# A graph layer on one core: natural edge order, one attribute transfer per chunk, a later flag read, a projection in bands

**Profiler page.** How to read it: one execution, slowest core, us unless ns; L and a number is a source line. 1 busy time by engine, 2 the same in 40 slices (tenths; PEclk the granted TensorE clock), 3 DMA queues, 4 the chain that set the end, 5 groups by cost and what they waited for, 6 DMA issues and landing times.

```text
span 329.2 us, 12166 instructions
## 1 busy us (share of the span) xinstructions
PE 297.7 (90%) x4295; PEld 279.4 (85%) x4295; DVE 250.6 (76%) x381; ACT 219.4 (67%) x879; POOL 212.2 (64%) x226
## 2 busy tenths in 40 slices
PE   0599577999999999999999999999999999979991
PEld 0499466999999999999999999999988999869970
DVE  2849385898888989898898888898887888848300
ACT  3658963877797769776976688668856896575000
POOL 8167774577767777776776777777777777670000
PEclk9999797999999999999999999999999999979855
DMA  7288777578677887886777678878777778750001
GB/s 174 73 212 194 184 170 168 129 176 188 165 186 166 185 183 165 183 187 163 184 175 183 178 169 181 191 167 179 174 185 183 167 181 173 188 117 3 2 0 30
DMA packets 135083, 51.54 MB, mean 157 GB/s; under 512 B 124411, under 2 KB 128027, under 8 KB 135065
## 3 DMA queue, kind: packets, MB, share of 16 engines
q1 hardware_dynamic: 128386, 49.43, 60.3%
q0 software_dynamic: 6528, 1.68, 6.6%
q10 hardware_dynamic: 150, 0.20, 0.2%
HBM read 50.04 MB, written 0.82 MB: 154 GB/s over the span
## 4 chain that ended last, share of the span: by engine, by line
SPq 52%; PE 23%; issue 14%; DVE 4%; DMA 3%; ACT 3%; ACTq 0%; DVEq 0%
SPq L277 30%; SPq L321 9%; PE picked L759 8%; PE picked L760 7%; SPq L308 6%; SPq L324 4%; SPq L313 3%; PE small L815 3%; PE block_sums L776 3%; ACT S L504 2%; DMA w_now<-w_t 2%; PE acc L789 1%; DMA xs<-in_x_dram 1%; DVE b L552 1%; DVE spare L548 1%
## 5 line engine op out<-in xcount | busy, mean ns | idle before, releaser
L440 POOL DMA_INDIRECT V<-h_dram,src_now x204 | 204.1, 1000 | 83.2 <-issue 68.3
L504 ACT ACTIVATE S<-hit,w_now 128x32 f32<-128x32 f16 x816 | 202.9, 338 | 64.5 <-DMA w_now<-w_t 61.2
L759 PE MATMUL picked<-h_hi,one_hot 128*128 128x208 f16 x1224 | 226.6, 255 | 2.7 <-issue 2.4
L760 PE MATMUL picked<-h_lo,one_hot 128*128 128x208 f16 x1224 | 225.9, 255 | 0.0
L622 DVE TENSOR_REDUCE V<-picked 128x64 f32<-128x832 f32 x153 | 156.4, 1022 | 49.1 <-PE picked L760 44.0
L759 PEld LDWEIGHTS picked<-h_hi,one_hot 128*128 128x128 f16 x1224 | 120.8, 99 | 9.9 <-issue 3.0
L760 PEld LDWEIGHTS picked<-h_lo,one_hot 128*128 128x128 f16 x1224 | 120.9, 99 | 0.5
L605 DVE TENSOR_SCALAR one_hot<-lo_bc,lo_id 128x1536 f16<-128x1536 f16 x102 | 62.6, 615 | 3.0 <-DMA lo_bc<-b_dram 3.0
L776 PE MATMUL block_sums<-V,S 128*32 128x80 f32 x1632 | 39.9, 240 | 0.0
L776 PEld LDWEIGHTS block_sums<-V,S 128*32 128x32 f32 x1632 | 30.1, 112 | 8.4 <-issue 8.4
L513 ACT COPY sums<-block_sums 128x80 f32<-128x80 f32 x51 | 10.7, 209 | 27.2 <-PE block_sums L776 26.8
(11 more groups left out here) (71 smaller groups left out, 41.7 us busy)
## 6 DMA issues: line engine op xcount, KB each, us to landing
V<-in_edge_attr_dram SPq DMA_DIRECT2D x204, 128.0 KB
lo_bc<-lo_dram SPq DMA_DIRECT2D x51, 336.0 KB
V<-h_dram,src_now POOLq DMA_INDIRECT x204
lo_bc<-lo_dram SPq DMA_DIRECT2D x51, 27.0 KB
lo_bc<-b_dram SPq DMA_DIRECT2D x51, 21.0 KB
src_now<-in_src_dram SPq DMA_DIRECT2D x51, 2.0 KB
w_now<-w_t SPq DMA_DIRECT2D x25, 16.0 KB
src_row<-in_src_dram SPq DMA_DIRECT2D x1, 384.0 KB
```

Of the source, the lines that this page charges most:

```text
L440: pool.indirect_dma_start(V[:, j, QUADS * GRP + g, F:G], None, h_dram, bass.IndirectOffsetOnAxis(src_now[:, j, g:g + 1], 0)).then_inc(rows ...
L504: last = nc.scalar.activation(S[:, j, t, :], hit[:, j, :, t], ACT.Copy, scale=w_now[:, j, t:t + 1])
L759: nc.tensor.matmul(picked(j, c)[:, g, :], edges, h_hi[:, k, :], start=(k == 0), stop=False)
L760: last = nc.tensor.matmul(picked(j, c)[:, g, :], edges, h_lo[:, k, :], start=False, stop=(k == PARTS - 1))
```

**Old kernel.**

| | before |
|---|---|
| time, median of 3 runs | 330.0 us (328.59 to 330.88) |
| the profiled execution: its own time / its span | 330.97 us / 329.2 us |
| TensorE matmul busy | 297.7 us (90%) |
| VectorE busy | 250.6 us (76%) |
| ScalarE busy | 219.4 us (67%) |
| GpSimd busy | 212.2 us (64%) |
| transfers | 51.54 MB in 135083 packets, 124411 of them under 512 bytes |

**Task.**

```python
h = relu(layernorm(x))                       # 3125 x 16
h = h @ W_node.T                             # 16 x 16
rf = edge_attr @ W_review.T                  # 103125 x 64 -> 103125 x 16
m = (h[src] + rf) * edge_weight
out = x + segment_sum(m, dst, num_segments=3125)
```

**Change tried.**

- All tables and transfers take the edges of a tile in their natural order (edge t*128 + p goes to partition p of tile t); before, partition p had four successive edges of a block of 512.
- A chunk's attributes come in one transfer, no longer in four, and those of the first round are issued before the node stores and the first broadcast. Later ones are issued at the end of each chunk's turn.
- The source numbers of the fetched blocks come from a table on the chip (`src_t`), made at the start with four transposes and one copy, and no longer from DRAM.
- TensorE's load of the flag and its branch come after both projections; VectorE writes the flag after the last round, and does the last additions before its branch. The four reductions for the flag are spread over the chunks of the first round.
- The bulk projection goes in bands of 32 output partitions, four matmuls where one was.
- In the last chunk the first two of four blocks, which only repeat edges, are left out of gather, one-hot, S, scatter and combine, and the last chunk's scatter precedes the bulk projection.
- The clearing of `agg` moves from GpSimd to VectorE.

```diff
-        def load_attr(eng, j, first, n, done):
-            for c in range(n):
-                eng.dma_start(V[:, j, c * GRP:(c + 1) * GRP, 0:F],
-                              attr[bass.ds(first + c * BLOCK, BLOCK), :].rearrange("(p g) f -> p g f", g=GRP)
-                              ).then_inc(done, 16)
+        def load_attr(eng, j, t0, t1, first, done):
+            eng.dma_start(V[:, j, t0:t1, 0:F],
+                          attr[bass.ds(first + t0 * P, (t1 - t0) * P), :].rearrange("(t p) f -> p t f", p=P)
+                          ).then_inc(done, 16)
+        def quads(i, j):
+            return range(SKIP, QUADS) if is_last(i, j) else range(QUADS)
...
             def stage_src(i, u, n):
-                for j in range(u * PER, u * PER + n):
-                    first = edge_start(i, j) + QUADS * BLOCK
-                    sp.dma_start(src_now[:, j, :], src[bass.ds(first, BLOCK)].rearrange("(p g) -> p g", g=GRP)
-                                 ).then_inc(src_staged[u], 16)
+                sp.dma_start(src_now[:, u * PER:u * PER + n, :].rearrange("p k g -> p (k g)"),
+                             src_t[:, bass.ds(i * ROUND + u * PER, n), :].rearrange("p k g -> p (k g)")
+                             ).then_inc(src_staged[u], 16)
...
+            for j in range(ROUND):
+                load_attr(sp, j, 0, TILES, edge_start(0, j), attr_loaded[j])
+
-            sp.wait_ge(lo_ready, HALVES)
+            sp.wait_ge(lo_ready, 1)
             sp.dma_start(lo_dram[0:R_SPLIT], lo16[0:R_SPLIT, :]).then_inc(lo_stored, 16)
...
-                    wait(sp, scattered[j], i)
-                    load_attr(sp, j, edge_start(i, j), CBLOCKS, attr_loaded[j])
                     if j % PER == 0:
                         if first_round and j == 0:
                             sp.wait_ge(w_table_ready, HALVES)
...
                         stage_weights(i, u, some)
+                    if not first_round:
+                        sp.wait_ge(scattered[j], i)
+                        load_attr(sp, j, SKIP * GRP if is_last(i, j) else 0, TILES, edge_start(i, j), attr_loaded[j])
...
             act.wait_ge(lo_row_ready, 1)
-            for c in range(HALVES):
-                nc.scalar.activation(in_order(lo16[:, :], c), tile_order(lo_row, c), ACT.Copy,
-                                     bias=float(LO_OFF + LO_BASE)).then_inc(lo_ready, 1)
+            nc.scalar.activation(lo16[:, :], lo_row, ACT.Copy, bias=float(LO_OFF + LO_BASE)).then_inc(lo_ready, 1)
+            nc.scalar.activation(srcf_row, src_row[:, ROW - BLOCK:ROW], ACT.Copy).then_inc(src_floats, 1)
+            act.wait_ge(src_turns, 1)
+            nc.scalar.copy(src_t[:, :, :].rearrange("p k g -> p g k"),
+                           src_turned[:, :, 0:NR].rearrange("p g (k h) -> p g k h", h=ROWS_PER)[:, :, :, ROWS_PER - 1]
+                           ).then_inc(src_table_ready, 1)
             act.wait_ge(var_ready, 1)
...
             def project_bulk():
                 for j in range(NODES_P):
-                    last = nc.tensor.matmul(small[0:BULK, j * H:(j + 1) * H], nodes[:, j, 0:BULK], w_cat_t[:, :],
-                                            start=True, stop=True)
+                    for p0 in range(0, BULK, W):
+                        p1 = min(p0 + W, BULK)
+                        last = nc.tensor.matmul(small[p0:p1, j * H:(j + 1) * H], nodes[:, j, p0:p1], w_cat_t[:, :],
+                                                start=True, stop=True, skip_group_check=True)
...
-            rounds(pe, products, after_first=sum_reach, before_last=read_flag)
+            rounds(pe, products, before_last=sum_reach)
+            scatter(FULL, REST - 1)
+            combine(FULL, REST - 2, REST)
+            pe.wait_ge(flag_ready, 1)
             pe.wait_ge(agg_written, FULL + 1)
             project_bulk().then_inc(projected, 1)
-            combine(FULL, REST - 2, REST)
-            scatter(FULL, REST - 1)
             combine(FULL, REST - 1, REST)
-
             pe.wait_ge(agg_written, FULL + 2)
-            with pe.If(flag[0] > 0):
+            project_tail().then_inc(projected, 1)
+
+            with pe.If(pe.value_load(outside[0:1, 0:1], min_val=0, max_val=P) > 0):
...
-            project_tail().then_inc(projected, 1)
```

More of the change, by code:

```diff
@@ L85, in gnn_kernel @@
     EDGE = 96
+    SKIP = OVER // BLOCK
+    CLEAR = OVER - SKIP * BLOCK
     BLOCKS = -(-N // BANK)
@@ L91, in gnn_kernel @@
     assert WHOLE + 1 == LO_ROWS and PART > 0 and (P - LO_ROWS) * PARTS >= BLK and X_SPLIT <= WHOLE
-    assert ROW < OVER < ROW + BLOCK and (NC - 1) * STEP > LAST_AT > (NC - 2) * STEP
+    assert SKIP == HALVES == QUADS - 1 and REST == QUADS and (NC - 1) * STEP > LAST_AT > (NC - 2) * STEP
     def by_node(a):
@@ L133, in gnn_kernel @@
         w_t = sb("w_t", [P, NR, ROW_TILES], F32)
+        src_t = sb("src_t", [P, NC, GRP], I32)
         first_at = sb("first_at", [P, NC], F32)
@@ L157, in gnn_kernel @@
         dstf_row, fifth, lo_row = (spare[0:NR, n * ROW:(n + 1) * ROW] for n in range(3))
+        srcf_row = spare[0:NR, 3 * ROW:3 * ROW + BLOCK]
         agg = sb("agg", [G, COLS], F32)
@@ L181, in gnn_kernel @@
         dst_turned = [quarters(acc), quarters(small)]
-        first_turned = picked_banks[1][:, 0, 0:NC]
-        wcat_turned = picked_banks[1][0:G, 2, 0:H]
+        src_turned = picked_banks[1][:, 0:2, :].rearrange("p a (b e) -> p (a b) e", b=2)
+        first_turned = picked_banks[1][:, 2, 0:NC]
+        wcat_turned = picked_banks[1][0:G, 3, 0:H]
         x_loaded, w_loaded, xs_cleared = sem("x_loaded"), sem("w_loaded"), sem("xs_cleared")
@@ L272, in load_rows, with is_last @@
             eng.dma_start(row[full:NR, :], flat[E - CHUNK:E].rearrange("(s e) -> s e", e=ROW)).then_inc(done, 16)
-        def load_attr(eng, j, first, n, done):
-            for c in range(n):
-                eng.dma_start(V[:, j, c * GRP:(c + 1) * GRP, 0:F],
-                              attr[bass.ds(first + c * BLOCK, BLOCK), :].rearrange("(p g) f -> p g f", g=GRP)
-                              ).then_inc(done, 16)
[L281 to L287, removed]
+        def load_attr(eng, j, t0, t1, first, done):
+            eng.dma_start(V[:, j, t0:t1, 0:F],
+                          attr[bass.ds(first + t0 * P, (t1 - t0) * P), :].rearrange("(t p) f -> p t f", p=P)
+                          ).then_inc(done, 16)
+        def is_last(i, j):
+            return isinstance(i, int) and i == FULL and j == REST - 1
+        def quads(i, j):
+            return range(SKIP, QUADS) if is_last(i, j) else range(QUADS)
         def picked(j, c):
@@ L317, in spread @@
             def spread(i, j):
-                first = i * (ROUND * CHUNK) + j * CHUNK
+                skipped = quads(i, j)[0] * BLOCK
+                first = i * (ROUND * CHUNK) + j * CHUNK + skipped
+                n = PICKED - skipped
                 for p0, p1 in ((0, X_SPLIT), (X_SPLIT, LO_ROWS)):
[L321 to L326, removed]
-            sp.wait_ge(lo_ready, HALVES)
+                    sp.dma_start(lo_bc[p0:p1, j, skipped:PICKED],
+                                 lo_dram.rearrange("s e -> (s e)")[bass.ds(first, n)].rearrange(
+                                     "(o e) -> o e", o=1).to_broadcast([p1 - p0, n])).then_inc(lo_loaded[j], 16)
+                sp.dma_start(lo_bc[LO_ROWS:P, j, skipped:PICKED],
+                             b_dram.rearrange("s e -> (s e)")[bass.ds(first, n)].rearrange(
+                                 "(o e) -> o e", o=1).to_broadcast([P - LO_ROWS, n])).then_inc(lo_loaded[j], 16)
+            for j in range(ROUND):
+                load_attr(sp, j, 0, TILES, edge_start(0, j), attr_loaded[j])
+            sp.wait_ge(lo_ready, 1)
             sp.dma_start(lo_dram[0:R_SPLIT], lo16[0:R_SPLIT, :]).then_inc(lo_stored, 16)
@@ L341, in _ @@
             sp.dma_start(last_nodes(h_dram), h_rows[WHOLE:LO_ROWS, 0:PART * H]).then_inc(h_stored, 16)
+            sp.wait_ge(src_table_ready, 1)
+            stage_src(0, 0, PER)
             sp.wait_ge(lo_stored, 64)
@@ L378, in load_again @@
                     sp.wait_ge(gen_added, s * BLOCKS + 1)
-                    load_attr(sp, 1, start, HALVES, gen_attr)
-                    for c in range(HALVES):
[L381 to L384, removed]
+                    load_attr(sp, 1, 0, ROW_TILES, start, gen_attr)
+                    sp.dma_start(ids_gen[:, :], src[bass.ds(start, ROW)].rearrange("(t p) -> p t", p=P),
+                                 allow_slow_non_contiguous=True).then_inc(gen_src, 16)
+                    sp.dma_start(dst_now[:, :], dst[bass.ds(start, ROW)].rearrange("(t p) -> p t", p=P),
+                                 allow_slow_non_contiguous=True).then_inc(gen_dst, 16)
                     sp.dma_start(w_gen[:, :], w_t[:, bass.ds(s, 1), :].rearrange("p s t -> p (s t)")
@@ L388, in _ @@
                 edge_rows(sp, load_again)
+                sp.wait_ge(out_ready, 4)
             sp.wait_ge(out_ready, 1)
@@ L450, in fetch_again @@
```

(96 more changed lines are left out.)

14 lines of the change are left out of this document (3 added, 11 removed).

**Forecast.** The prediction took TensorE to bound the steady part at 5.28 us a chunk, with only the two ends able to move. About 12 us at the end, 2.5 before the last round and 2 at the start: 330 less 17, 313 us, range 305 to 323.

**Effect.** Run time went down by 6.8%.

The changed kernel takes 307.09 us (median of 4 runs, 306.81 to 307.81) against 330.26 us (4 runs, 328.59 to 330.88): a ratio of 0.9318, 95% interval 0.929 to 0.9346, or 23.2 us less. Its profiled execution took 306.81 us with a span of 305.1 us.

A forecast was written before the change was run, and what follows sets the result against it.

The forecast's parts named there:

- The tail: End of the kernel: banded projection, flag's branch moved and two gather blocks dropped, together about 12 us less.
- the row of chunks: Steps between scatters: 2.5 us less ahead of the last round and a net 2 us less at the start.
- TensorE sets the pace; one attribute transfer instead of four leaves that as it was: Steady part, 100 to 200 us: TensorE bounds a chunk at 5.28 us; reordered edges and fewer transfers change nothing.
- The lost time at the start: Stretches 30 to 40 and 40 to 100 us: 4.6 and 6.5 us lost against the steady pace.
- Attributes loaded early: Start: early loads take back about 5 us, delay the first gather's stores perhaps 3 us, a net 2 us less.
- The flag's load ahead of the last round: Ahead of the last round: removing TensorE's register load of the flag gives 2.5 us less.
- The bands: Bulk projection in the tail: 208 small passes take about 4.9 us instead of 10.38, so 5.4 us less.
- The flag's branch: Tail projection: its 3.99 us wait at the branch, which now comes after it, goes: about 3.7 us less.
- the blocks left out: Last chunk: two gather blocks of about 1.4 us each go, 2.8 us less.
- The way to end slower: Steady stretch: slower 256-byte attribute reads set 5.6 us or more a chunk, about 335 us; chance of slower 0.07.

**Why the prediction was right, and where its terms were not.**

The forecast was 313 us with a range of 305 to 323; 307.09 us was measured. The direction was right, and 23.2 us came where 17 were forecast. The tail was right in sum, 12.3 us for about 12; the row of chunks was misread: with the later start taken off it gave 11.8 us where 4.5 were counted. That the time still fell inside owes something to a range 18 us wide.

**Main cause.** Two things gave the 23.2 us. One is the row of chunks, measured by the scatters, one group of 32 passes on TensorE to a chunk: from the first scatter to the 49th it is 16.3 us shorter, less 4.5 us that the first scatter comes later. The other is the tail, from the 49th scatter to the end, 12.3 us shorter. The row was held by two things at once: TensorE's stops for the flag, and SyncE's issue queue, which needed 5.5 us a chunk where TensorE needs 5.30. With the flag's moves alone in the old kernel the time fell by 5.1 us, with one attribute transfer for four alone by 2.3 us, with both together by 13.6 us (316.19 us); the row took 271.05 us before, 267.61 and 268.79 with either, 259.21 with both. Of the rest, the bands of the projection gave 5.7 us and the early attribute load took 5.2 us away; about 9 us, 5.4 of them at the start and 3.6 to 3.9 at the end, come from moves that no run took apart.

**"TensorE sets the pace; one attribute transfer instead of four leaves that as it was": wrong for the row.** This was the step that failed. From 100 to 200 us TensorE was indeed never idle, but only because its stop up to 51 us, where it waited for the flag's sum, had let SyncE get ahead. On average the old row already went at SyncE's pace, the stop included: from the second to the 47th scatter it took 247.1 us for 45 steps from one scatter to the next, 5.49 us each, and by 242 us the lead was spent and longer steps came up. With the flag's moves alone, which take that stop away, no such lead built up: steps of 5.5 us and more showed all along, and from 100 to 200 us there were 1524 matmuls instead of 1554. One transfer for four on top of that took the time from 324.05 to 316.19 us, a gain that the forecast put at nothing. The page of the kernel before had said so: 52% of the chain that ended last was SyncE's queue, 30% the attribute issues alone, and ScalarE waited 61.2 us for weights that SyncE issues. The forecast worked from the busy time of stretches and did not use that line. The Trainium skill's page "DMA: Bandwidth & Descriptors", section "Issuing engines are not separate DMA queues", calls the sequencer's time to start a transfer "usually small relative to the DMA itself"; here what counted was not the transfer but the chunk, and of the 5.5 us that the queue needed for one the four attribute issues took 2.77 us.

**The lost time at the start: right in size, put down to the wrong thing.** The forecast found 11.1 us lost between 30 and 100 us, named late attributes alone for them and counted a net 2 us back. 6.05 us of them were the flag's sum after the first round, with a wait of 3.97 us for VectorE in it and a granted clock of 0.50 from 52 to 54 us behind it. Put back into the changed kernel, the sum makes its step 6.7 us longer. This term was not in the forecast at all.

**Attributes loaded early, "a net 2 us": they cost.** The forecast set 5 us of gain against 3 us of cost. The first scatter came 4.50 us later, and the next two steps lost 0.4 us where they had lost 5.2: a gain of 0.3 us on paper. But with the attributes of the first round issued in their turn the changed kernel takes 301.86 us, 5.2 us less, and its first steps lose no more than 0.4 us either. So it was not the early load that cured the start. The four early transfers keep SyncE from 4.9 to 13.4 us, and the stores that the first gather needs stand behind them. What did cure the start was not isolated: one attribute transfer alone left 6.0 us lost there, and the natural edge order, the table of source numbers or the weights issued ahead of the attributes are what remains. The traces point to the weights: from 28 to 46 us ScalarE waited 4.5 us for them in the old kernel and TensorE 3.6 us for ScalarE, and with the attributes in their turn ScalarE waited 0.7 us and TensorE not for ScalarE. No run moved the weights alone.

**The flag's load ahead of the last round, 2.5 us: right.** The step with it lost 3.98 us in the old kernel, and 2.3 us when the load was put back into the changed one, with the same idle 2.15 us on TensorE.

**The tail, 12 us: right in sum.** It fell by 12.34 us; two of its three terms were off by about 1 us, in opposite directions. The bands were put at 5.4 us; undoing them alone costs 5.7 us. The flag's branch was put at 3.7 us; with the flag moved in the old kernel, its tail shrinks by 2.8 to 3.1 us. The rest, 3.6 to 3.9 us, is the blocks left out (put at 2.8 us) and the new order of scatter and projection, which no run took apart. The 208 passes of the bands took 3.6 us of busy time against 10.4 us for the 52 wide ones, faster still than the scatter's pace of 0.76 us for 32. The Trainium skill's page "TensorE: Matmul & The Clock Gate", Part 3, says that small matmuls on different tiles of the array, the column of a tile being set by where the output starts (0, 32, 64 or 96), can run concurrently. The bands start at those partitions, and the trace fits: a pass is shown 0.21 us long, and one begins about every 0.015 us. It does not show what a pass waited for.

**The way to end slower** was that reads of separate 256-byte rows move more slowly than runs of 1 KB. They did not: 185 GB/s from 100 to 200 us against 177, at the same 1554 matmuls.

**What to carry to other kernels.**

When a stretch has two paces close together, here 5.30 us a chunk on TensorE and 5.5 us on the issuing queue, a stop on one of them hides the other, and a cure for one alone shows little (5.1 and 2.3 us, against 13.6 with both): look at the chain that ended last, and at which queue never waits, before calling an engine the bound. An issue loop that hardly waits, here 1.9 us in the whole row, sets a pace of its own, whatever the busy shares say. At the start, do not put large transfers (here four of 512 KB) on a queue ahead of a few small stores that everything else waits for.

**What the runs showed of the hardware.**

- The bulk projection's passes over 112 weight columns, read with a stride from `agg`, began at five a microsecond at a granted clock of 1.00 and at five at 0.50. In bands of 32 columns about 65 began in a microsecond at 1.00, and 27 in 0.4 us at 0.50. What holds the passes is open; it is not the clock.
- One attribute issue of 512 KB took 0.43 us of SyncE's time in the changed kernel (median of all), one of 128 KB 0.54 us before: the time went with the number of issues and not with their bytes. At the start of the changed kernel, where the DMA engines were busy 0.85 of the first 10 us, an issue of the same kind took up to 4.05 us.
- After 5.06 us of idling the changed kernel's first gather passes followed one another every 0.17 us instead of 0.09, at a granted clock of 0.53 from 24.0 to 27.6 us; that chunk's gather took 6.1 us. With the first attributes in their turn TensorE had idled 1.38 us there, the granted clock was 1.00, and the gather took 4.4 us.
